# Another order of the passes of a down projection, with one chunk of token blocks loaded and summed twice

## The chip, the cores and the metric

The kernel runs on the 8 cores of one Trainium2 chip, one launch. Each core computes 1024 of the 8192 token rows (4 sequences of 2048 tokens, two cores to a sequence). No core talks to another. The metric is the time of the slowest core in microseconds.

## The reference, cut to what matters

One layer: attention and a gated feed-forward part, each between layer norms and with a residual. The change is in the last product and what follows it.

```python
x = x + layernorm(attention(layernorm(x)))
# feed-forward, int32 weights of 0..255, one scale for each output row
g = layernorm(x) @ ((Wg - 128) * gate_scale[:, None]).T
u = layernorm(x) @ ((Wu - 128) * up_scale[:, None]).T
h = silu(g) * u                                       # 8192 hidden columns
y = h @ ((Wd - 128) * down_scale[:, None]).T          # 2048 columns
out = x + layernorm(y)
```

The down projection of one core is 1024 tokens x 8192 x 2048 columns, in bf16 with fp32 accumulation.

## The kernel before

Attention, its output projection and the gate and up products come first (to about 1443 us); the change doesn't touch them. They leave the hidden rows h as 16 units of 512 hidden columns: four units in SBUF, and 12 (STORED) written to a DRAM scratch, hscr.

**Passes.** The down projection is cut into 4 chunks of 2048 hidden columns (four units each, UNIT_SETS) and 2 halves of 1024 output columns. One chunk with one half is a pass; there are 8 (NPASS), and pass i has chunk i // 2 and half i % 2. The last one, pass 7 (FULL), has code of its own. A pass is a Strassen-Winograd product of 2 x 2 blocks: 7 products instead of 8 in the order STEPS_D = 1, 5, 6, 3, 7, 2, 4, each over 4 token blocks of 128 (two halves p of a step, two blocks each) with 8 matmuls of 128 x 128 by 512 columns a block. So a pass has 7 x 4 x 8 = 224 matmuls. After each half step TensorE increments dn; VectorE then reads two banks of PSUM (`read`, L1698) and adds them into an fp32 accumulator in SBUF, `acc(c, q, t)`, with q the quarter of 512 output columns (q = 0, 1 are half 0; q = 2, 3 half 1) and t the token tile of 128. Step k of a pass waits for the reads of step k - 2.

**Operands of a pass.** The token side of a chunk has four loaded blocks, A11, S3, A22, A12 (S3's place first holds A21), and four sums on VectorE (`s_sum`, L1657): S1 = A21 + A22, S2 = S1 - A11, S4 = A12 - S2, S3 = A11 - A21. The weight side of a pass has four loads (`down_load`, POOL, int32 cast to bf16 on the way), a subtraction of 128 on ScalarE for each, and four sums T1 to T4 on VectorE (`t_sum`, L1634). Products 5 and 6 need S1 and S2, product 3 needs S4, product 7 needs S3 and T3, product 4 needs T4. The token blocks serve both passes of a chunk. All blocks sit in fixed places and are handed on by name: what held one block of chunk u holds another of chunk u + 1 (HEIRS_H, `heir`), likewise for weights by pass (HEIRS_W).

**Order on the engines.** Each engine runs its own list in program order. The table `plan` says behind which read of which pass VectorE makes which sum. In the even passes S4 and S3 of the chunk and T3, T4 stand behind the reads of steps 0 and 1. In the odd passes S1 and S2 of the next chunk stand behind the second reads of steps 5 and 6, with T1 and T2 behind the first reads. SyncE loads A11, S3, A22, A12 of chunk u in pass 2u - 1, one behind each of the steps 0 to 3 (L521), two DMAs of 512 KB each; then dsc_b, the down scales spread over the partitions, and the first residual tile. POOL loads the weights of pass i + 1 in pass i, one block behind each of the steps 0 to 3.

**The end.** Half 0 is finished in pass 6. POOL then multiplies its 16 tiles by the down scales (`scale`, L690), from step 4 of pass 6 into pass 7, before it takes part in pass 7. VectorE makes the layer norm statistics of each scaled tile (`first_half`, L1720): five at the end of pass 6, eleven spread over pass 7. Pass 7 goes by token block g = 0 to 3, all products of a block before the next one: 1, 5, (4 of g - 1), 6, 3, 2, 7. Product 6 accumulates onto product 1 in the same bank and so waits until VectorE has read C11 there (`last_read`, "s1"), product 7 likewise for C12 ("s2"). VectorE reads (`last_read`, L1768), scales half 1 (`scaled`), makes its statistics (`second_half`) and finishes a tile (`finish`); ScalarE normalizes it (`final`), and POOL issues a DMA that adds it onto the residual in the output (`accumulate`) for six of the eight tiles. The last two are added on VectorE (`residual`) and written by SyncE.

Of the kernel before, what the change touches and what calls it, by code (L numbers as in the profile page):

```python
# [13 lines left out]
OP = mybir.AluOpType  # L14
# [9 lines left out]
NP = 8  # L24
# [364 lines left out]

UNIT_SETS = [[11, 12, 13, 14], [0, 1, 2, 3], [4, 5, 6, 7], [8, 9, 10, 15]]
NPASS = 8
FULL = NPASS - 1

# [45 lines left out]
def sp_program(c, e):  # L441
    s = c.s

    def xt(t):

        e.wait_ge(s.ln_done, t + 1)

        e.wait_ge(s.v_mm, t - FS + 1)
        if t >= NK + FS:
            e.wait_ge(s.own_cp, t - NK - FS + 1)  # L450
        e.dma_start_transpose(out=c.fm[t % FS].rearrange("p (d o) -> p d o", d=16),
                              in_=c.l1[t % 2]).then_inc(s.xt_in[t % 2], 16)

    for t in range(NX):
        if t == XS:

            e.wait_ge(s.wk_in[2], 16)
        if t == NK:

            e.wait_ge(s.wv_in[2], 16)  # L460
        if t >= XS:
            e.wait_ge(s.ln_done, t - XS + 1)
        e.dma_start(out=c.xt[t % XS], in_=c.xb[t * 128:(t + 1) * 128, :]).then_inc(s.x_in[t % XS], 16)
        if t == 0:
            e.dma_start(out=c.eye_f[:], in_=c.eye).then_inc(s.eye_in, 16)
        if t == XS:
            e.dma_start(out=c.kcos_s, in_=c.kcos).then_inc(s.const_in, 16)
            e.dma_start(out=c.ksin_s, in_=c.ksin).then_inc(s.const_in, 16)
        if t == NK:
            e.dma_start(out=c.kT[64:65, :], in_=c.ones).then_inc(s.ones_in, 16)  # L470
            e.dma_start(out=c.qcos_s[:], in_=c.qcos).then_inc(s.const_in, 16)
            e.dma_start(out=c.qsin_s[:], in_=c.qsin).then_inc(s.const_in, 16)
            e.dma_start(out=c.mask_s[:], in_=c.mask).then_inc(s.const_in, 16)
        if t - XS >= NK:
            xt(t - XS)
    for t in range(NX - XS, NX):
        xt(t)


    for g in range(NG):  # L480
        if g >= 2:

            e.wait_ge(s.s_mm, 36 * (g - 1))
        elif g == 0:

            e.wait_ge(s.own_cp, NX - NK)
        for hf in range(2):
            e.wait_ge(s.q_rot, g * 2 + hf + 1)
            e.dma_start_transpose(out=c.qT128[g % 2][:, hf * 2048:(hf + 1) * 2048].rearrange("p (a t) -> p a t", a=16),
                                  in_=c.qrot[g][:, hf].rearrange("p h t r -> p (h t r)")).then_inc(s.q_in[hf], 16)  # L490


    for hf in range(2):
        e.wait_ge(s.q_in[hf], 16 * NG)
    e.dma_start(out=c.xo[0], in_=c.xown[0:128, :]).then_inc(s.xo_in[0], 16)
    e.wait_ge(s.pv_mm, NST)
    e.dma_start(out=c.xo[1], in_=c.xown[128:256, :]).then_inc(s.xo_in[1], 16)
    for p in range(NP):
        e.wait_ge(s.x2_add, p + 1)
        e.dma_start(out=c.out[p * 128:(p + 1) * 128, :], in_=c.ap[p % 2]).then_inc(s.x2_st[p % 2], 16)  # L500
        if p + 2 < NP:
            e.dma_start(out=c.xo[p % 2], in_=c.xown[(p + 2) * 128:(p + 3) * 128, :]).then_inc(s.xo_in[p % 2], 16)

        e.wait_ge(s.l3_done, p + 1)
        e.dma_start_transpose(out=c.ln3.rearrange("p (d o) -> p d o", d=16)[:, :, p * 128:(p + 1) * 128],
                              in_=c.l3[p % 2]).then_inc(s.l3_in[p % 2], 16)


    for n, unit in enumerate(STORED):
        e.wait_ge(s.h_done, 8 * (unit + 1))  # L510
        at = (unit % 10) * 4096
        rows = c.hslot[:, at:at + 4096].rearrange("p (b t) -> p b t", b=4)
        for r in range(2):
            e.dma_start(out=c.hscr[n, r].rearrange("p (b t) -> p b t", b=4),
                        in_=rows[:, :, r * 512:(r + 1) * 512]).then_inc(s.hs_st[n], 16)


    for u in range(1, 4):
        for n, name in enumerate(QUARTERS):

            e.wait_ge(s.dn, 14 * (2 * u - 1) + 2 * n + 2)  # L521
            r, k = {"A11": (0, 0), "S3": (1, 0), "A22": (1, 1), "A12": (0, 1)}[name]
            for x in range(2):
                at = STORED.index(UNIT_SETS[u][2 * k + x])
                e.wait_ge(s.hs_st[at], 32)
                e.dma_start(out=token_block(c, u, name)[:, 4 * x:4 * x + 4, :],
                            in_=c.hscr[at, r].rearrange("p (b t) -> p b t", b=4)).then_inc(s.h_in[n], 16)

    for k in range(2):
        e.dma_start(out=c.dsc_b[k], in_=c.dsc[:, k * 1024:(k + 1) * 1024].partition_broadcast(128)).then_inc(s.dq_in[k], 16)  # L530
    for k in range(2):
        e.wait_ge(s.x2_st[k], 4 * 16)
    for n in range(NP - NACC):
        t = TILES[NACC + n]
        if n:
            e.wait_ge(s.ac_st[0], 16)
        e.dma_start(out=c.xr[n], in_=c.out[t * 128:(t + 1) * 128, :].rearrange("p (q r) -> p q r", q=4)).then_inc(s.xr_in[n], 16)
    for n in range(NP - NACC):
        t = TILES[NACC + n]
        for hf in range(2):  # L540
            e.wait_ge(s.out_add, 2 * n + hf + 1)
            e.dma_start(out=c.out[t * 128:(t + 1) * 128, hf * 1024:(hf + 1) * 1024].rearrange("p (q r) -> p q r", q=2),
                        in_=c.xr[n][:, 2 * hf:2 * hf + 2]).then_inc(s.out_st, 16)
    for n in range(NACC):
        e.wait_ge(s.ac_st[n], 16 if TILES[n] < 4 else 32)
    e.wait_ge(s.out_st, 4 * 16)
# [5 lines left out]
def pool_program(c, e):  # L552
    s = c.s
# [93 lines left out]
    def down_load(i, name):  # L647

        q, k = {"B11": (0, 0), "T3": (1, 0), "B22": (1, 1), "B21": (0, 1)}[name]
        for x in range(2):  # L650
            e.dma_start(out=weight_block(c, i, name)[:, x * 2048:(x + 1) * 2048],  # L651
                        in_=c.wd_p[2 * (i % 2) + q, UNIT_SETS[i // 2][2 * k + x]]).then_inc(
                            s.wd_in[4 * (i % 2) + BLOCKS.index(name)], 16)

    for n in range(NGRP):
# [15 lines left out]
        sums(n)  # L671


    for i in range(FULL):
        for n, name in enumerate(BLOCKS):

            e.wait_ge(s.dn, 14 * i + 2 * n + 2)
# [9 lines left out]
        into = target(c, 1, "C21" if name == "s4" else "C22", g, 1)  # L687
        e.tensor_tensor(out=into, in0=into, in1=c.stage[n % 2], op=OP.add).then_inc(s.pool_add, 1)

    def scale(n):  # L690

        t, q = SCALED[n]
        if t % 4 == 0:
            e.wait_ge(s.rd, 14 * (FULL - 1) + 8 + 2 * (n // 4))
        e.tensor_tensor(out=acc(c, q, t), in0=acc(c, q, t), in1=c.dsc_b[0][:, q * 512:(q + 1) * 512],
                        op=OP.mult).then_inc(s.y_pool, 1)

    def accumulate(n):

        t = TILES[n]  # L700
# [6 lines left out]
            e.dma_start(out=c.out[t * 128:(t + 1) * 128, 1536:2048], in_=acc(c, 3, t),  # L707
                        accum_op=OP.add).then_inc(s.ac_st[n], 16)

    e.wait_ge(s.dq_in[0], 16)  # L710
    for n in range(15):
        scale(n)
    add(0)
    scale(15)
    for g in range(1, 4):
        add(3 * g - 2)
        add(3 * g - 1)
# [11 lines left out]
def pe_program(c, e):  # L729
# [251 lines left out]

    def operands(i, name):

        u = i // 2
        wait = {1: lambda: None,
                5: lambda: (e.wait_ge(s.t_rdy, 4 * i + 1), e.wait_ge(s.s_rdy, 4 * u + 1)),
                6: lambda: (e.wait_ge(s.t_rdy, 4 * i + 2), e.wait_ge(s.s_rdy, 4 * u + 2)),
# [17 lines left out]
    def tile_product(i, name, dst, a):  # L1005
        _, an, bn = DOWN[name]
        for k in range(8):
            ins = e.matmul(dst, token_block(c, i // 2, an)[:, k, a * 128:(a + 1) * 128],  # L1008
                           weight_block(c, i, bn)[:, k * 512:(k + 1) * 512],
                           start=(k == 0 and name in (1, 2, 5)), stop=(k == 7), skip_group_check=True)  # L1010
        return ins
# [316 lines left out]
def dve_program(c, e):  # L1328
# [328 lines left out]
    def s_sum(u, name, b0=0, b1=8):  # L1657
# [6 lines left out]
        else:  # L1664
            for q in {"S1": ("S3", "A22"), "S2": ("A11",), "S4": ("A12",), "S3": ()}[name]:
                e.wait_ge(s.h_in[QUARTERS.index(q)], 32 * u)
            e.wait_ge(s.dn, 14 * (2 * u - 1) + {"S1": 10, "S2": 12, "S4": 14, "S3": 14}[name])
        if name != "S1":
            e.wait_ge(s.s_rdy, 4 * u + {"S2": 1, "S4": 2, "S3": 1}[name])
        if name == "S1":  # L1670
# [27 lines left out]
    def read(i, k, p):  # L1698
# [1 line left out]
        e.wait_ge(s.dn, 14 * i + 2 * k + p + 1)  # L1700
        name = STEPS_D[k]
        b = 2 * p + (4 if DOWN[name][0] == "O" else 0)
        into = target(c, i % 2, READS_D[name], 2 * p, 2)

        if k == 3:
            e.wait_ge(s.rd, 14 * i + 4 + p + 1)
# [17 lines left out]

    plan = {}
    for i in range(NPASS):
        u = i // 2
        if i == 0:
            plan[(0, 0, 0)] = [("S", 0, "S2"), ("Z", 0, "B21")]
            plan[(0, 0, 1)] = [("S", 0, "S4")]  # L1730
            plan[(0, 1, 0)] = [("T", 0, "T3")]
            plan[(0, 1, 1)] = [("S", 0, "S3")]
            plan[(0, 2, 0)] = [("T", 0, "T4")]
        elif i % 2 == 0:
            plan[(i, 0, 0)] = [("S", u, "S4")]
            plan[(i, 0, 1)] = [("T", i, "T3")]
            plan[(i, 1, 0)] = [("S", u, "S3")]
# [4 lines left out]
        if i < FULL:  # L1742
            plan[(i, 5, 0)] = [("T", i + 1, "T1")]
            plan[(i, 6, 0)] = [("T", i + 1, "T2")]
            if i % 2:
                plan[(i, 5, 1)] = [("S", u + 1, "S1")]
                plan[(i, 6, 1)] = [("S", u + 1, "S2")]
    plan[(FULL - 1, 5, 1)] = [("J", n, "") for n in (0, 1, 2)]
    plan[(FULL - 1, 6, 1)] = [("J", n, "") for n in (3, 4)]

    for i in range(FULL):
        if i == 1:
# [79 lines left out]
    for g in range(4):  # L1832
        last_read(g, "s1")
        if g == 0:
            t_sum(FULL, "T3")
            t_sum(FULL, "T4")
        else:
            scaled(g - 1, 2)
            scaled(g + 3, 3)
# [1 line left out]
            second_half(g + 3, 3)  # L1841
            finish(g - 1)
        last_read(g, "s2")
        if g < 3:
            first_half(5 + g)
        last_read(g, "z2")
        scaled(g, 3)
        if g:
# [1 line left out]
            second_half(g, 3)  # L1850
            last_read(g, "y")
            second_half(g + 3, 2)
            first_half(11 + g)
            finish(g + 3)
            if g < 3:
                first_half(9 + g)
        else:
            second_half(g, 3)
            first_half(8)
            last_read(g, "y")  # L1860
            first_half(9)
    first_half(15)
    scaled(3, 2)
    scaled(7, 3)
    second_half(3, 2)
# [91 lines left out]
```

## Time and profile before

| | us |
|---|---|
| runs of the kernel | 1875.97 median of 3 (1875.07 to 1876.04) |
| the profiled execution | 1872.51 |
| its span on the slowest core (core 1) | 1871.0 |
| spans of the eight cores | 1856.5 to 1871.0 |
| busy on core 1: TensorE, VectorE, ScalarE, GpSimd | 1772.6, 1201.0, 1044.7, 570.1 |
| the down stage's 1792 matmuls (L1008), busy | 389.4 |
| what TensorE idles just before them | 6.1 |

The span is the time from the first to the last instruction of a core. "Idle before" is time in which an engine stood still ahead of an instruction, and the releaser is the instruction that ended it. PE is TensorE, DVE VectorE, ACT ScalarE, POOL GpSimd, SP SyncE; a q behind a name is that engine's sequencer. Times in the rows are counted from the start of the span.

### The profile page before, as it was taken

Reading aid. Unit: us, or ns where it says so; the run is one execution under the profiler, and the core shown is the slowest. Engines: PE = TensorE matmul, PEld = TensorE weight load, DVE = VectorE, ACT = ScalarE, POOL = GpSimd, SP = SyncE. Lnnn points to the kernel's source line nnn. Section 1 sums busy time; section 2 is a strip of 40 time slices with the busy share of each in tenths; the row PEclk is TensorE's granted clock in tenths of the full one; section 3 lists DMA queues with packets and bytes.
Section 4 is the critical chain, followed back from the end, with each engine's and each line's share of the span. In section 5 each row is a group of like instructions: output and inputs, shape, how many; then the busy total and the mean of one; then the engine's idle time right before and its main releaser. Section 6 shows DMA issues by size and latency. Waiting matters only on the chain.

```text
span 1871.0 us, 28698 instructions; the slowest of 8 cores (1856.5 to 1871.0 us)
## 1 busy us (share of the span) xinstructions
PE 1772.6 (95%) x9188; PEld 871.0 (47%) x9188; DVE 1201.0 (64%) x1802; ACT 1044.7 (56%) x1201; POOL 570.1 (30%) x773
## 2 busy tenths in 40 slices
PE   4899999999989999999999999999999999999993
PEld 2345666666534444444444444444444444444441
DVE  5786887888647875555555555555556756575684
ACT  3452888888972136666666666666664333231333
POOL 1010333333330004444444444444444000000272
PEclk9999999999999999999999999999999999999997
DMA  9872323334196645556666555554457585756728
GB/s 206 203 186 55 58 46 69 69 69 69 46 159 192 183 99 103 106 108 113 113 113 111 105 109 108 110 90 91 91 90 117 109 180 90 164 106 147 169 30 173
DMA packets 135042, 213.06 MB, mean 114 GB/s; under 512 B 78033, under 2 KB 96849, under 8 KB 128881
## 3 DMA queue, kind: packets, MB, share of 16 engines
q0 software_dynamic: 34096, 128.01, 40.8%
q1 hardware_dynamic: 100802, 83.22, 16.2%
q8 instruction: 79, 1.29, 0.3%
q14 instruction: 65, 0.53, 0.1%
HBM read 285.13 MB, written 29.36 MB: 168 GB/s over the span
## 4 chain that ended last, share of the span: by engine, by line
PE 84%; DMA 6%; ACT 3%; issue 3%; DVE 3%; POOL 0%; DVEq 0%; ACTq 0%; SPq 0%; POOLq 0%
PE ps L976 40%; PE ps L1008 17%; PE ps L894 6%; PE ps L854 6%; PE ps L874 5%; PE ps L811 4%; PE ps L763 3%; DMA slab<-hscr 3%; ACT slab L1178 2%; PE ps L750 2%; DMA slab<-xb 1%; DMA slab<-wk_p 1%; DMA slab<-wv_p 1%; PE ps L921 0%; PE ps L772 0%
## 5 line engine op out<-in xcount | busy, mean ns | idle before, releaser
L976 PE MATMUL ps<-slab 128*128 128x512 bf16 x3472 | 749.9, 379 | 1.6 <-ACT slab L1233 1.6
L976 PEld LDWEIGHTS ps<-slab 128*128 128x128 bf16 x3472 | 339.6, 98 | 411.7 <-issue 2.6
L1008 PE MATMUL ps<-slab 128*128 128x512 bf16 x1792 | 389.4, 380 | 6.1 <-DVE slab L1712 2.3
L1233 ACT COPY slab<-ps 128x512 f32<-128x512 f32 x310 | 180.2, 585 | 215.2 <-PE ps L976 214.4
L1178 ACT ACTIVATE slab<-ps 128x1024 bf16<-128x1024 f32 (+1 forms) x288 | 274.6, 976 | 40.2 <-PE ps L854 36.5
L1008 PEld LDWEIGHTS ps<-slab 128*128 128x128 bf16 x1792 | 175.4, 98 | 219.9 <-issue 11.2
L1225 ACT ACTIVATE slab<-slab,qt 128x2048 bf16<-128x2048 bf16 x124 | 241.6, 1995 | 53.8 <-DMA slab<-wg_p 33.6
L1276 ACT ACTIVATE slab<-slab,qt 128x4096 bf16<-128x4096 bf16 x28 | 103.9, 3710 | 238.0 <-DMA slab<-wd_p 238.0
L598 POOL TENSOR_TENSOR slab<-slab,mask_s 128x128 bf16<-128x128 bf16 (+1 forms) x320 | 120.8, 388 | 265.7 <-ACT slab L1178 264.4
L1577 DVE TENSOR_TENSOR slab<-ps,slab 128x512 f32<-128x512 f32 x62 | 42.9, 691 | 217.8 <-PE ps L976 208.5
L854 PE MATMUL ps<-slab 65*128 65x512 bf16 (+7 forms) x768 | 165.3, 316 | 17.3 <-ACT slab L1178 16.8
L1714 DVE TENSOR_TENSOR slab<-ps,slab 128x1024 f32<-128x1024 f32 x82 | 100.3, 1223 | 103.9 <-PE ps L1008 102.8
L874 PE MATMUL ps<-slab 128*128 128x512 bf16 (+7 forms) x768 | 165.0, 316 | 1.3 <-POOL slab L598 1.2
L639 POOL TENSOR_TENSOR slab<-slab 128x512 f32<-128x512 f32 x62 | 109.6, 1768 | 168.4 <-ACT slab L1233 168.3
L811 PE MATMUL ps<-slab 128*128 128x256 bf16 x1024 | 147.5, 272 | 4.7 <-DVE qt L1376 4.7
L651 POOL DMA_DIRECT2D slab<-wd_p x64 | 34.4, 543 | 300.0 <-PE ps L1008 191.3
L1484 DVE RECIPROCAL slab<-ps 64x512 f32<-64x512 f32 x32 | 107.4, 3355 | 8.2 <-PE ps L874 7.1
L811 PEld LDWEIGHTS ps<-slab 128*128 128x128 bf16 x1024 | 93.8, 97 | 40.6 <-issue 6.0
L642 POOL TENSOR_TENSOR slab<-slab 128x512 f32<-128x512 f32 x62 | 79.1, 1276 | 108.5 <-ACT slab L1233 108.5
L894 PE MATMUL ps<-slab 128*128 128x512 bf16 x512 | 110.7, 379 | 0.0
L854 PEld LDWEIGHTS ps<-slab 65*128 65x128 bf16 x768 | 68.8, 97 | 60.0 <-issue 36.7
L874 PEld LDWEIGHTS ps<-slab 128*128 128x128 bf16 x768 | 66.4, 97 | 53.8 <-issue 3.3
(136 smaller groups left out, 1808.0 us busy)
## 6 DMA issues: line engine op xcount, KB each, us to landing
slab<-wg_p POOLq DMA_DIRECT2D x64, 512.0 KB, 8.2
slab<-wu_p POOLq DMA_DIRECT2D x64, 512.0 KB, 7.9
slab<-wd_p POOLq DMA_DIRECT2D x64, 512.0 KB, 10.1
slab<-xb SPq DMA_DIRECT2D x16, 1024.0 KB, 7.3
hscr<-slab SPq DMA_DIRECT2D x24, 512.0 KB, 10.6
slab<-hscr SPq DMA_DIRECT2D x24, 512.0 KB, 20.8
slab<-wq_p POOLq DMA_DIRECT2D x8, 1024.0 KB, 9.0
slab<-xown SPq DMA_DIRECT2D x8, 1024.0 KB, 7.6
```

What stands on the lines that cost most here:

```text
L598: ins = e.tensor_tensor(out=view, in0=view, in1=c.mask_s[:, None, :].broadcast_to((128, n, 64)), op=OP.mult)
L639: own.inc(e.tensor_tensor(out=cp[3], in0=cp[3], in1=cp[4], op=OP.add))
L811: ins = e.matmul(bank(c, q_bank(g, p))[:, 0:256], c.xown_t[:, dm * 1024 + p * 128:dm * 1024 + (p + 1) * 128], c.wq[g % 2][:, dm * 256:(dm ...
L854: ins = e.matmul(bank(c, 2 * (i % 2) + b)[:, off:off + n], c.kT[:, g * 2048 + cc * 128:g * 2048 + (cc + 1) * 128], c.qT[g % 2][:, at:at + ...
L874: ins = e.matmul(bank(c, 4 + ch)[:, q0 - ch * 512:q0 - ch * 512 + n], c.v[:, vcol:vcol + 128], c.p[i % PS][:, b * 512 + off:b * 512 + off ...
L894: return e.matmul(bank(c, (p * 4 + j) % 6), c.attT[:, dm * 1024 + p * 128:dm * 1024 + (p + 1) * 128], c.wo[j][:, dm * 512:(dm + 1) * 512], ...
L976: ins = e.matmul(bank(c, chain_bank(n, name)), weight(n, wn)[:, k * 128:(k + 1) * 128], tokens(tn, k), start=(k == 0 and m not in AFTER), ...
L1008: ins = e.matmul(dst, token_block(c, i // 2, an)[:, k, a * 128:(a + 1) * 128], weight_block(c, i, bn)[:, k * 512:(k + 1) * 512], start=(k ...
L1178: e.activation(out=c.p[i % PS][:, c0:c1], in_=bank(c, 2 * (i % 2), 2)[:, c0:c1], func=ACT.Exp, bias=0.0, scale=1.0).then_inc(s.exp_done, 1)
L1225: e.activation(out=w, in_=w, func=ACT.Identity, bias=c.zpv, scale=1.0).then_inc(s.w_z, 1)
L1233: e.copy(out=c.cp[n % 2][m], in_=bank(c, chain_bank(n, PRODUCTS[m][0]))).then_inc(s.copied, 1)
L1484: own.inc(e.reciprocal(out=c.rden[nr:nr + 64, 0:512], in_=bank(c, 4)[dr:dr + 64, :]))
```

## The change

The passes get a list of chunks (GEN) and a list of halves (COLS) in place of i // 2 and i % 2. The order of (chunk, half) was (0,0) (0,1) (1,0) (1,1) (2,0) (2,1) (3,0) (3,1); it is now (0,0) (0,1) (1,0) (1,1) (2,0) (3,0) (3,1) (2,1). So half 0 is complete after pass 5. The blocks of the third chunk are needed by passes 4 and 7, which don't follow one another; they are loaded from hscr and summed a second time, as a fifth entry of UNIT_SETS. FIRST lists the passes that begin a set of token blocks: 0, 2, 4, 5, 7.

- Token blocks are loaded in the passes 1, 3, 4 and 6 (before: 1, 3 and 5), and each load also waits until the four sums of the set before are made. S1 and S2 of a set are made at the end of the pass before it (1, 3, 4, 6), S4 and S3 in its first pass (2, 4, 5, 7).
- The loads of dsc_b stand ahead of the fifth set's loads.
- POOL's 16 scales stand behind its weight loads of pass 5 and ahead of those of pass 6. All 16 statistics of half 0 stand in pass 6, two behind each of the first eight reads.
- In the last pass S4, S3 and T4 take new places in VectorE's order; the eleven statistics are gone from it.

```diff
-UNIT_SETS = [[11, 12, 13, 14], [0, 1, 2, 3], [4, 5, 6, 7], [8, 9, 10, 15]]
+UNIT_SETS = [[11, 12, 13, 14], [0, 1, 2, 3], [4, 5, 6, 7], [8, 9, 10, 15], [4, 5, 6, 7]]
+GEN = [0, 0, 1, 1, 2, 3, 3, 4]
+COLS = [0, 1, 0, 1, 0, 0, 1, 1]
+FIRST = [GEN.index(u) for u in range(5)]
+LAST0 = 5
...
-    for u in range(1, 4):
+    for u in range(1, 5):
+        if u == 4:
+            for k in range(2):
+                e.dma_start(out=c.dsc_b[k], in_=c.dsc[:, k * 1024:(k + 1) * 1024].partition_broadcast(128)).then_inc(s.dq_in[k], 16)
         for n, name in enumerate(QUARTERS):
-            e.wait_ge(s.dn, 14 * (2 * u - 1) + 2 * n + 2)
+            e.wait_ge(s.dn, 14 * (FIRST[u] - 1) + 2 * n + 2)
+            e.wait_ge(s.s_rdy, 4 * u - 4 + {"A11": 4, "S3": 4, "A22": 4, "A12": 4}[name])
...
-                        in_=c.wd_p[2 * (i % 2) + q, UNIT_SETS[i // 2][2 * k + x]]).then_inc(
+                        in_=c.wd_p[2 * COLS[i] + q, UNIT_SETS[GEN[i]][2 * k + x]]).then_inc(
...
     for i in range(FULL):
+        if i == LAST0 + 1:
+            e.wait_ge(s.dq_in[0], 16)
+            for n in range(2 * NP):
+                scale(n)
         for n, name in enumerate(BLOCKS):
...
-            e.wait_ge(s.rd, 14 * (FULL - 1) + 8 + 2 * (n // 4))
+            e.wait_ge(s.rd, 14 * LAST0 + 8 + 2 * (n // 4))
...
-    e.wait_ge(s.dq_in[0], 16)
-    for n in range(15):
-        scale(n)
     add(0)
-    scale(15)
...
-            if i % 2:
+            if i + 1 in FIRST:
                 plan[(i, 5, 1)] = [("S", u + 1, "S1")]
                 plan[(i, 6, 1)] = [("S", u + 1, "S2")]
-    plan[(FULL - 1, 5, 1)] = [("J", n, "") for n in (0, 1, 2)]
-    plan[(FULL - 1, 6, 1)] = [("J", n, "") for n in (3, 4)]
+    for n in range(16):
+        plan.setdefault((FULL - 1, n // 4, n // 2 % 2), []).append(("J", n, ""))
...
     for g in range(4):
         last_read(g, "s1")
         if g == 0:
+            s_sum(GEN[FULL], "S4")
             t_sum(FULL, "T3")
-            t_sum(FULL, "T4")
...
         last_read(g, "s2")
-        if g < 3:
-            first_half(5 + g)
+        if g == 0:
+            s_sum(GEN[FULL], "S3")
         last_read(g, "z2")
         scaled(g, 3)
         if g:
...
-            first_half(11 + g)
             finish(g + 3)
-            if g < 3:
-                first_half(9 + g)
         else:
+            t_sum(FULL, "T4")
             second_half(g, 3)
-            first_half(8)
             last_read(g, "y")
-            first_half(9)
-    first_half(15)
```

## Rows read from the trace of the kernel before

**Rows 1.** Spans and granted clocks of the cores.
```profile
core 0: 1856.5 us, clock 0.990
core 1: 1871.0 us, clock 0.987
```
**Rows 2.** TensorE's timeline, down stage, core 1: start, us, instructions, idle before.
```profile
1442.77 96.86 PE L1008 MATMUL ps<-slab 128*128 128x512 bf16 x448
1541.93 98.54 PE L1008 MATMUL ps<-slab 128*128 128x512 bf16 x448 [2.31 <-DVE slab L1712]
1641.08 96.85 PE L1008 MATMUL ps<-slab 128*128 128x512 bf16 x448 [0.60 <-DVE slab L1714]
1739.19 51.96 PE L1008 MATMUL ps<-slab 128*128 128x512 bf16 x240 [1.26 <-DVE slab L1714]
1791.52 5.34 PE L1008 MATMUL ps<-slab 128*128 128x512 bf16 x24 [0.36 <-DVE slab L1780]
1798.39 39.87 PE L1008 MATMUL ps<-slab 128*128 128x512 bf16 x184 [1.54 <-DVE slab L1780]
```
**Rows 3.** TensorE's timeline, down stage, core 0.
```profile
1440.66 342.04 PE L1008 MATMUL ps<-slab 128*128 128x512 bf16 x1552
```
**Rows 4.** VectorE's timeline where the chunk changes, and S3 of pass 4.
```profile
1538.36 2.29 DVE L1671 TENSOR_TENSOR slab<-slab 128x4096 bf16<-128x4096 bf16 x1 [4.24 <-DMA slab<-hscr]
...
1654.18 2.28 DVE L1675 TENSOR_TENSOR slab<-slab 128x4096 bf16<-128x4096 bf16 x1
...
1735.62 2.29 DVE L1671 TENSOR_TENSOR slab<-slab 128x4096 bf16<-128x4096 bf16 x1 [3.20 <-DMA slab<-hscr]
1737.83 1.22 DVE L1714 TENSOR_TENSOR slab<-ps,slab 128x1024 f32<-128x1024 f32 x1
...
1742.30 2.28 DVE L1673 TENSOR_TENSOR slab<-slab 128x4096 bf16<-128x4096 bf16 x1
1744.49 1.22 DVE L1714 TENSOR_TENSOR slab<-ps,slab 128x1024 f32<-128x1024 f32 x1
```
**Rows 5.** Passes 5 to 7: stretch, its us, busy time of each engine, clock, DMA share.
```profile
1689.50:1737.90 48.40, 48.40 (x225) 21.76 (x223) 24.95 (x19) 11.13 (x3) 4.22 (x8) 1.00 0.82 186
1739.20:1787.60 48.40, 48.40 (x225) 21.98 (x226) 35.92 (x25) 18.56 (x6) 21.21 (x20) 1.00 0.55 107
1787.60:1838.30 50.70, 48.76 (x225) 21.57 (x223) 43.08 (x67) 20.82 (x33) 32.84 (x23) 1.00 0.53 81
```
**Rows 6.** The chain that ended last, at the third change of chunk.
```profile
1710.85 24.61 DMA slab<-hscr
```
**Rows 7.** Stretches of the tail as in rows 5, and VectorE's last instruction.
```profile
1820.00:1830.00 10.00, 10.00 (x48) 4.58 (x47) 8.55 (x17) 4.96 (x7) 5.63 (x5) 1.00 0.95 162
...
1850.00:1860.00 10.00, 0.00 (x0) 0.00 (x0) 1.40 (x3) 0.00 (x0) 0.00 (x0) 0.50 1.09 278
...
1850.66 0.75 DVE L1828 SCALAR_TENSOR_TENSOR slab<-slab,rstd 128x512 f32<-128x512 f32 x1
```
**Rows 8.** POOL's timeline: eleven of the sixteen scales.
```profile
1775.43 20.07 POOL L695 TENSOR_TENSOR slab<-slab 128x512 f32<-128x512 f32 x11 [1.82 <-DVE slab L1714]
```
**Rows 9.** VectorE's statistics as a group in pass 7: busy us, mean ns.
```profile
L1718 DVE BATCH_NORM_STATS2 qt<-slab 128x6 f32<-128x512 f32 x24 | 15.8, 682 | 0.1
```
**Rows 10.** VectorE's timeline: T2, T3 and T4 of pass 7.
```profile
1785.49 2.96 DVE L1648 TENSOR_TENSOR slab<-slab 128x4096 bf16<-128x4096 bf16 x1
1791.29 3.08 DVE L1651 TENSOR_TENSOR slab<-slab 128x4096 bf16<-128x4096 bf16 x1
1794.30 3.35 DVE L1654 TENSOR_TENSOR slab<-slab 128x4096 bf16<-128x4096 bf16 x1
```
**Rows 11.** Stretches behind the gap of 2.31 us, columns as in rows 5.
```profile
1542.00:1544.00 2.00, 2.00 (x7) 0.77 (x7) 2.00 (x2) 0.33 (x1) 0.00 (x0) 0.69 0.00 0
1544.00:1546.00 2.00, 2.00 (x6) 0.76 (x5) 2.00 (x2) 0.00 (x0) 0.00 (x0) 0.50 0.00 0
```

More of the change, by code:

```diff
@@ L527, in sp_program @@
                             in_=c.hscr[at, r].rearrange("p (b t) -> p b t", b=4)).then_inc(s.h_in[n], 16)
-    for k in range(2):
-        e.dma_start(out=c.dsc_b[k], in_=c.dsc[:, k * 1024:(k + 1) * 1024].partition_broadcast(128)).then_inc(s.dq_in[k], 16)
     for k in range(2):
@@ L671, in pool_program, with scale @@
         sums(n)
+    def scale(n):
+        t, q = SCALED[n]
+        if t % 4 == 0:
+            e.wait_ge(s.rd, 14 * LAST0 + 8 + 2 * (n // 4))
+        e.tensor_tensor(out=acc(c, q, t), in0=acc(c, q, t), in1=c.dsc_b[0][:, q * 512:(q + 1) * 512],
+                        op=OP.mult).then_inc(s.y_pool, 1)
     for i in range(FULL):
+        if i == LAST0 + 1:
+            e.wait_ge(s.dq_in[0], 16)
+            for n in range(2 * NP):
+                scale(n)
         for n, name in enumerate(BLOCKS):
@@ L688, in add @@
         e.tensor_tensor(out=into, in0=into, in1=c.stage[n % 2], op=OP.add).then_inc(s.pool_add, 1)
-    def scale(n):
-        t, q = SCALED[n]
-        if t % 4 == 0:
-            e.wait_ge(s.rd, 14 * (FULL - 1) + 8 + 2 * (n // 4))
-        e.tensor_tensor(out=acc(c, q, t), in0=acc(c, q, t), in1=c.dsc_b[0][:, q * 512:(q + 1) * 512],
-                        op=OP.mult).then_inc(s.y_pool, 1)
     def accumulate(n):
@@ L982, in operands @@
     def operands(i, name):
-        u = i // 2
+        u = GEN[i]
         wait = {1: lambda: None,
@@ L1007, in tile_product @@
         for k in range(8):
-            ins = e.matmul(dst, token_block(c, i // 2, an)[:, k, a * 128:(a + 1) * 128],
+            ins = e.matmul(dst, token_block(c, GEN[i], an)[:, k, a * 128:(a + 1) * 128],
                            weight_block(c, i, bn)[:, k * 512:(k + 1) * 512],
@@ L1666, in s_sum @@
                 e.wait_ge(s.h_in[QUARTERS.index(q)], 32 * u)
-            e.wait_ge(s.dn, 14 * (2 * u - 1) + {"S1": 10, "S2": 12, "S4": 14, "S3": 14}[name])
+            e.wait_ge(s.dn, 14 * (FIRST[u] - 1) + {"S1": 10, "S2": 12, "S4": 14, "S3": 14}[name])
         if name != "S1":
@@ L1702, in read @@
         b = 2 * p + (4 if DOWN[name][0] == "O" else 0)
-        into = target(c, i % 2, READS_D[name], 2 * p, 2)
+        into = target(c, COLS[i], READS_D[name], 2 * p, 2)
         if k == 3:
@@ L1726, in dve_program @@
     for i in range(NPASS):
-        u = i // 2
+        u = GEN[i]
         if i == 0:
@@ L1733, in dve_program @@
             plan[(0, 2, 0)] = [("T", 0, "T4")]
-        elif i % 2 == 0:
+        elif i in FIRST:
             plan[(i, 0, 0)] = [("S", u, "S4")]
```

## The prediction

> **What bounds the kernel now.** I read the spans of the cores first, then TensorE's timeline over the down stage, a table by pass, VectorE's timeline at a change of chunk and in the last pass, and then the DMAs of the tail. Times marked E+ are counted from the moment when TensorE would end a pass without a gap.
>
> The slowest core sets the metric, and core 1 ends 14.5 us behind core 0 [rows 1]. On core 1 TensorE is all but unbroken: two passes take 96.85 us, so one takes 48.4, and what it loses are gaps of 2.31, 0.60 and 1.26 us ahead of passes 2, 4 and 6, and of 0.36 and 1.54 us early in pass 7 [rows 2]. A product of one tile (8 matmuls) is a 28th of a pass, 1.73 us. The first three stand where the chunk changes; the last two are waits for VectorE within the first token block (g=0) of the last pass. Core 0 has none of the first three: its matmuls run 342.04 us without a gap [rows 3].
>
> How a change of chunk loses time is to be seen in [rows 4]. S1 of the new chunk waits 3.20 us for the DMA from hscr and starts at 1735.62, 2.3 us before the pass ends (1641.08 + 96.85 = 1737.93, [rows 2]). The last two reads of the pass are queued behind it, and TensorE's next pass needs the first of them. The blocks are late since a pass that loads them has its DMA engines busy for 0.82 of the time, and one without them 0.55 [rows 5]; the landing that S1 waited for took 24.61 us [rows 6].
>
> The last pass is worked tile by tile: TensorE needs at E+1.7, E+3.5 and so on what it needs at E+7, E+14 in another pass. There VectorE is busy 43.08 of 50.7 us [rows 5], and behind TensorE's end comes a tail in which the DMA engines are full (shares 0.95 from 1820 to 1830 and 1.09 from 1850 to 1860) [rows 7].
>
> **The change, part by part.** *No change of chunk ahead of pass 6, one ahead of pass 5 instead.* The removed gap is 1.26 us on core 1. The new one: in pass 4 the load of A11 waits for this chunk's S3 sum, which stands behind a read of step 1. In pass 4 that sum ends at 1656.46 [rows 4], 15.4 us behind the pass's start at 1641.08 [rows 2]; the end of step 0 (6.9 us) was enough before, so A11 goes 8.5 us later. If DMA work is only put off while the weight loads use the engines, S1's blocks land at the same time, and the gap is again 1.26. Bounds: nothing (as on core 0 [rows 3]), and 2.31, the largest gap in core 1's rows [rows 2], plus 1.7 for the clock, see below. I take 1.26, the nearest row, so this part sums to 0. The Trainium skill ("DMA: Bandwidth & Descriptors", Queues, rings and completion order) says that each DMA engine goes round its queues packet by packet; by that rule the weights of the other queue use the 8.5 us, and the gap would be the same 1.26; were the two queues served one after the other, A11's 8.5 us would reach S1, and the gap would be over 8. The shares of [rows 5] agree with the first, though no row shows this order of loads.
>
> *Scales (16 on POOL) and first-half statistics (16 on VectorE) move.* Eleven scales take 20.07 us, up to 1795.5 [rows 8], 8 us into pass 7; all sixteen now begin at step 4 of pass 5 and end 8 to 10 us into pass 6. They are now ahead of the loads for pass 7 on POOL's queue; the first of these (B11) goes about 2 us late, needed only at step 5: 0. Statistics cost 0.68 us each [rows 9]. In pass 6 four a step, with two reads of 1.22 and T3 or T4, put VectorE at 7.5 to 8.2 us in steps 0 and 1 against 6.9 of TensorE. TensorE waits for the reads of two steps back, so a lag of 2 us is covered, and step 2 has no sum: 0. Eleven statistics leave pass 7 and five leave the end of pass 6.
>
> *A change of chunk now stands ahead of the last pass.* This is the term that decides. S2 takes the place of two statistics behind the last read, and S4 and S3 come into g=0. I lay VectorE's order over the times of [rows 4], with E = 1737.93 there: S1 at E-2.3, the two reads and T2 as they stand, S2 at E+4.4, and the next instruction at E+6.6 (the row of 1744.49). That instruction is now the read of C11 (0.68 us), on which TensorE's product 6 waits. TensorE has finished products 1 and 5 at E+3.5 and goes on at E+7.3: a gap of 3.9 us. From there:
> S4 ends at E+9.5, and product 3 starts then (product 6 ended at E+9.1);
> T3 ends at E+11.7, the read of C12 at E+12.3, S3 at E+14.5;
> product 7 needs S3 and starts at E+14.55.
> Before, E was 1739.19 + 48.4 = 1787.6 and product 7 started at 1798.39 [rows 2], E+10.8. The term is 14.55 - 10.8 = +3.8 us. Sums are taken at 2.28 [rows 4] and not at 2.96 to 3.35 [rows 10], which they took beside the scales on POOL. T4 (2.3) stands behind the next read and the scaling; product 4 asks for it at E+18, when it is ready. Bounds: if the blocks land before S1's turn, all of VectorE is 3.1 us earlier and product 7 starts at E+11.45, +0.65; if S1 starts at E-1.3, as it did ahead of pass 2 (1538.36 [rows 4] against 1442.77 + 96.86 = 1539.63 [rows 2]), +4.8.
>
> *The clock.* After the gap of 2.31 us the granted clock was 0.69 and 0.50 for four microseconds, that is down to 1.2 GHz [rows 11], and these two passes took 98.54 instead of 96.85: 1.7 us. After the gaps of 1.54 and 1.26 no such loss shows [rows 2]. The new gap of 3.9 us would fall into this. Here the loss is covered: product 6 then ends by E+10.8, product 3 at E+12.5, product 2 at E+14.3, and product 7 still waits for S3 at E+14.55. The Trainium skill ("TensorE: Matmul & The Clock Gate", Part 1) has activity release the gate and idleness close it; the sum by it is the one above, and [rows 11] agree.
>
> *The rest of pass 7 and the tail.* VectorE has eleven statistics less in pass 7. Most of them fill time in which it would wait for TensorE. One (0.6 us from start to start, as an estimate from its 0.68) stands ahead of the aggregate of the second tile written out, and three in VectorE's last stretch, which ends at 1850.66 + 0.75 [rows 7], 13 us behind TensorE's last matmul (1798.39 + 39.87, [rows 2]), so it is VectorE's own backlog. The DMA engines are full from about the second output transfer on [rows 7], so what comes off the end lies between 0.6 and 1.8. I take 0.6, since full DMA engines take up what is issued sooner. The loads of dsc and of the first residual tile keep their distance from the ends of passes: 0.
>
> **Sum:** 0 + 0 + 3.8 - 0.6 = +3.2 us. The profiled execution took 1872.51 (span 1871.0 and 1.5 around it), so 1875.7 there; the median shown is 1875.97, 3.5 above the profiled one, so 1875.97 + 3.2 = 1879.2.
>
> **Rivals.**
> *Blocks in time.* S1 does not wait in pass 6. Then +0.65 for product 7, 0 to 1.26 saved ahead of pass 5, 0.6 of the tail: -0.6, about 1875.4. For it: core 0; against it: core 1, the slowest, lost time at each of three changes of chunk [rows 2].
> *VectorE is the bound of the last pass (the other side).* Its work there falls by 11 x 0.68 = 7.5 and by 0.7 + 0.8 + 1.1 = 2.6 of what the sums beside POOL took over 2.28 [rows 10], and rises by two sums of 2.3 and by 0.9 (S2 for two statistics): -4.6 us. If VectorE's total decides, the end comes 4.6 sooner, 1871.4. It decides only where VectorE never waits and S3 isn't on TensorE's path; VectorE idles 7.6 us of the 50.7 [rows 5], which speaks against it.
> *Both gaps grow.* A11 late reaches S1 of the chunk ahead of pass 5, the gap there passes 2.31 and the clock falls: 2.31 + 1.7 - 1.26 = +2.8; and the last-pass term is at its bound of 4.8. Then 2.8 + 4.8 - 0.6 = +7.0, 1883.0. For it: gaps of 2.31 did occur on this very core.
>
> **How the numbers follow.** Forecast (+3.2, itself between 1877.5 and 1881) 0.5; blocks in time 0.2; both gaps grow 0.2; VectorE the bound 0.1. The range takes in all but the last and a little beyond the third for costs off both bounds: 1873.5 to 1885. A change of 0.2% (3.75 us) is about what a measurement tells from none, and the forecast lies just below it. Its upper part, some 0.23, and the third case are slower: 0.43; the rest of it and the second are same: 0.47; faster 0.1.
>
> **What would show it.** Right: no gap of TensorE ahead of pass 6, one near 1.3 us ahead of pass 5; in pass 7 a gap of about 4 us before product 6, caused by the read of C11, and another before product 7; a start of product 7 near E+14.5; a granted clock below 1 right behind the first; sums at 2.3 us. VectorE's idle time at S1 of the last change is the size to watch. Wrong: blocks that land before VectorE asks; a gap over 3 us ahead of pass 5; or a tail that comes in by much more than 1 us behind TensorE's last matmul.

## The result and the profile after

The changed kernel takes 1882.73 us (median of 7 runs) against 1877.3 for the kernel before in the same runs; the ratio is 1.0035, 95% interval 1.0025 to 1.0046, about 6.6 us slower. Of both kernels some runs, up to 2192 us, were disturbed; they are in the medians and not in the ratio. On the same chip as the last experiments the ratio was 1.0036 (1.0022 to 1.0049).

Line numbers after are those before plus 8 in the lines shown. Core 1 is followed below, so that its rows can be laid beside those of before; the slowest core is now core 5. The spans of the three slowest cores, which answer to [rows 1]:

```profile
core 1: 1878.5 us, clock 0.988
core 3: 1878.9 us, clock 0.986
core 5: 1881.2 us, clock 0.987
```

TensorE's timeline in the down stage, core 1, the columns of [rows 2]:

```profile
1444.05 96.86 PE L1016 MATMUL ps<-slab 128*128 128x512 bf16 x448
1543.66 98.41 PE L1016 MATMUL ps<-slab 128*128 128x512 bf16 x448 [2.76 <-DVE slab L1720]
1643.41 48.51 PE L1016 MATMUL ps<-slab 128*128 128x512 bf16 x224 [1.34 <-DVE slab L1722]
1694.74 100.31 PE L1016 MATMUL ps<-slab 128*128 128x512 bf16 x464 [2.82 <-DVE slab L1722]
1800.04 6.71 PE L1016 MATMUL ps<-slab 128*128 128x512 bf16 x24 [4.99 <-DVE slab L1788]
1807.34 39.87 PE L1016 MATMUL ps<-slab 128*128 128x512 bf16 x184 [0.59 <-DVE slab L1683]
```

The gap ahead of pass 6 is gone. One of 2.82 us stands ahead of pass 5, and two ahead of products 6 and 7 of the first token block in pass 7. The row of 1694.74 holds passes 5 and 6 and products 1 and 5 of pass 7 without a gap, so E, the end of pass 6, is 1694.74 + 96.85 = 1791.59, and product 7 starts at E+15.75 (before: E+10.8).

VectorE's timeline on core 1 shows what pass 7 waits for. First the S1 of pass 5's set, then the last change of chunk, the counterpart of [rows 4] and [rows 10]:

```profile
1691.17 2.29 DVE L1679 TENSOR_TENSOR slab<-slab 128x4096 bf16<-128x4096 bf16 x1 [4.76 <-DMA slab<-hscr]
...
1790.08 2.29 DVE L1679 TENSOR_TENSOR slab<-slab 128x4096 bf16<-128x4096 bf16 x1 [3.99 <-DMA slab<-hscr]
1792.29 1.22 DVE L1722 TENSOR_TENSOR slab<-ps,slab 128x1024 f32<-128x1024 f32 x1
1793.42 2.28 DVE L1656 TENSOR_TENSOR slab<-slab 128x4096 bf16<-128x4096 bf16 x1
1795.62 1.22 DVE L1722 TENSOR_TENSOR slab<-ps,slab 128x1024 f32<-128x1024 f32 x1
1796.76 2.53 DVE L1681 TENSOR_TENSOR slab<-slab 128x4096 bf16<-128x4096 bf16 x1
1799.21 0.68 DVE L1788 TENSOR_TENSOR slab<-ps,slab 128x512 f32<-128x512 f32 x1
1799.81 2.28 DVE L1685 TENSOR_TENSOR slab<-slab 128x4096 bf16<-128x4096 bf16 x1
1802.01 2.28 DVE L1659 TENSOR_TENSOR slab<-slab 128x4096 bf16<-128x4096 bf16 x1
1804.21 0.68 DVE L1788 TENSOR_TENSOR slab<-ps,slab 128x512 f32<-128x512 f32 x1
1804.81 2.28 DVE L1683 TENSOR_TENSOR slab<-slab 128x4096 bf16<-128x4096 bf16 x1
```

VectorE has no idle time from S1 (1790.08) to S3 (1804.81): read, T2, read, S2, read of C11, S4, T3, read of C12, S3. TensorE's product 6 follows the read of C11 (1799.21), product 7 follows S3. S1 of the last set waits 0.7 us (core 4) to 4.75 us (core 3) for its blocks, and the gaps before product 6 differ with it.

The same core by stretches, the columns of [rows 5]: pass 4, pass 6, pass 7 up to product 7.

```profile
1643.40:1691.90 48.50, 48.49 (x224) 21.82 (x224) 31.37 (x21) 13.78 (x4) 4.22 (x8) 1.00 0.81 169
...
1743.20:1791.60 48.40, 48.40 (x226) 21.91 (x224) 34.82 (x34) 16.12 (x5) 13.16 (x13) 1.00 0.85 176
1791.60:1807.30 15.70, 10.16 (x40) 3.99 (x38) 15.70 (x11) 0.59 (x1) 1.26 (x1) 0.89 0.15 62
```

Pass 6, which now loads token blocks too, has its DMA engines at a share of 0.85, against 0.55 before [rows 5].

POOL's timeline, with the first addition of pass 7 and the first output transfer:

```profile
1795.88 1.26 POOL L708 TENSOR_TENSOR slab<-slab 128x512 f32<-128x512 f32 x1 [23.34 <-ACT slab L1293]
...
1819.50 1.24 POOL L716 DMA_DIRECT2D out<-slab  x1 [2.90 <-ACT slab L1312]
```

The spans of core 1, 1871.0 and 1878.5, differ by 7.5 us, which come from these places (core by core these sizes differ: on core 5 the gap ahead of pass 2, where nothing was changed, is 3.88 us):

| | us | forecast |
|---|---|---|
| the stage starts later (1444.05 against 1442.77), nothing of the change | +1.3 | |
| ahead of passes 2 and 4, where nothing was changed (gaps 2.76, 1.34 against 2.31, 0.60; clock) | +1.0 | |
| gap ahead of pass 5, less the one ahead of pass 6 | +1.6 | 0 |
| product 7 of pass 7 at E+15.75, not E+10.8 | +4.95 | +3.8 |
| from TensorE's end to the span's end, 31.3 against 32.7 | -1.4 | -0.6 |

The last row says little: over the eight cores this distance is 26.5 to 32.7 us before and 24.9 to 31.3 after, with the same median of 27.8.

### The profile page after: what moved, and what is told of

It reads as the page before. It is cut to its first block, busy times and chain, and to the rows that moved or that the text cites. A ratio compares the mean times of both kernels' runs of the same rounds, so it can differ in the third digit from the quotient of the medians.

```text
span 1881.2 us, 28749 instructions; the slowest of 8 cores (1860.2 to 1881.2 us)
## 1 busy us (share of the span) xinstructions
PE 1774.8 (94%) x9188; PEld 871.5 (46%) x9188; DVE 1223.7 (65%) x1806; ACT 1040.4 (55%) x1201; POOL 571.0 (30%) x773
## 4 chain that ended last, share of the span: by engine, by line
PE 81%; DMA 8%; ACT 4%; DVE 3%; issue 3%; POOL 0%; DVEq 0%; SPq 0%; ACTq 0%; POOLq 0%
PE ps L984 40%; PE ps L1016 16%; PE ps L902 6%; PE ps L862 6%; PE ps L882 5%; PE ps L819 4%; DMA slab<-hscr 4%; ACT slab L1186 2%; PE ps L771 2%; PE ps L758 2%; DMA slab<-xb 1%; DMA slab<-wk_p 1%; DMA slab<-slab 1%; DMA slab<-wv_p 1%; PE ps L780 0%
## 5 line engine op out<-in xcount | busy, mean ns | idle before, releaser
L862 PE MATMUL ps<-slab 65*128 65x512 bf16 (+7 forms) x768 | 165.3, 316 | 17.3 <-ACT slab L1186 16.8
```

What stands on the lines that cost most here:

```text
L862: ins = e.matmul(bank(c, 2 * (i % 2) + b)[:, off:off + n], c.kT[:, g * 2048 + cc * 128:g * 2048 + (cc + 1) * 128], c.qT[g % 2][:, at:at + ...
```

## The experiments

Each ratio is to the kernel before on the same chip, with its 95% interval.

**Blocks of the fifth set not loaded** (two runs).

```diff
-        for n, name in enumerate(QUARTERS):
+        for n, name in enumerate(QUARTERS if u < 4 else ()):
...
-                e.wait_ge(s.h_in[n], 32 * u)
+                e.wait_ge(s.h_in[n], 32 * min(u, 3))
```

> The changed kernel without the loads of the fifth set of token blocks (8 DMAs of 512 KB in pass 6); the four sums of that set are still made, from whatever lies in the buffers, so the part of the product in pass 7 that uses them is left out of the result. Theory (the late blocks and VectorE's queue in token block g=0 of the last pass add up): S1 does not wait, the gap before product 6 falls from 5.0 to about 0.8 us, product 7 starts 11.5 us behind the end of pass 6 instead of 15.7, and the time is 4 us under the changed kernel's, ratio to before about 1.0015. Rival (the sums alone cost it, the blocks' lateness is hidden): product 7 still near 15 us, ratio 1.0035.

> The changed kernel without the loads of the fifth set (the four sums of it take what lies in the buffers), once more and now beside the changed kernel. Theory: product 7 starts 12.7 us behind the end of pass 6 against 15 to 16 on the slow cores with the loads; 3 us less than the changed kernel, a difference of 0.0015 in the ratio. Rival: no difference.

> The changed kernel as it is, on the same chip as the run beside it. Theory: ratio to before 1.0035 as measured first.

Measured: 1.0030 (1.0018 to 1.0042) both times, and 1.0036 (1.0022 to 1.0049) for the changed kernel beside the second. TensorE's timeline of the second, core 3:

```profile
1692.64 101.99 PE L1016 MATMUL ps<-slab 128*128 128x512 bf16 x464 [2.50 <-DVE slab L1722]
1795.45 1.89 PE L1016 MATMUL ps<-slab 128*128 128x512 bf16 x8 [0.82 <-DVE slab L1788]
1797.89 3.61 PE L1016 MATMUL ps<-slab 128*128 128x512 bf16 x16 [0.55 <-DVE slab L1685]
1803.83 39.87 PE L1016 MATMUL ps<-slab 128*128 128x512 bf16 x184 [2.32 <-DVE slab L1683]
```

The gap before product 6 is 0.82 us on every core, as forecast. Products 1 and 5 end at 1692.64 + 101.99 = 1794.63, so E is 1791.2 and product 7 starts at E+12.7, not 11.5. The rows of S4 and T3 on VectorE and of POOL's first addition name the rest:

```profile
1795.22 2.28 DVE L1685 TENSOR_TENSOR slab<-slab 128x4096 bf16<-128x4096 bf16 x1
1797.42 3.35 DVE L1659 TENSOR_TENSOR slab<-slab 128x4096 bf16<-128x4096 bf16 x1
...
1795.46 3.17 POOL L708 TENSOR_TENSOR slab<-slab 128x512 f32<-128x512 f32 x1 [23.34 <-ACT slab L1293]
```

T3 took 3.35 us and not 2.28, and POOL's first addition of pass 7 ran beside it; in the kernel before, this addition waited behind the scales. The Trainium skill ("SBUF — State Buffer", SBUF: two separate sides) has VectorE with two SBUF inputs and a GpSimd instruction that reads SBUF share one pair of ports, which the one that starts first keeps for its whole instruction while the other waits. The rows agree: the addition began during S4 and ended 1.2 us (about its own length alone, 1.26) behind T3's start, and T3 took 1.07 us longer. In the changed kernel measured beside this run, product 7 starts at E+14.5 to E+15.8 on the four slow cores, so 1.8 to 3.1 us there are late blocks. The time does not settle it: the difference of 0.0006 lies within both intervals, and only the traces show it; 0.0015 had been expected.

**A11 late** (the kernel before, pass 5: A11 waits for the fifth half step, 17.3 us into the pass; S3, next in the queue, goes 3.5 us later with it).

```diff
-            e.wait_ge(s.dn, 14 * (2 * u - 1) + 2 * n + 2)
+            e.wait_ge(s.dn, 14 * (2 * u - 1) + (5 if (u, name) == (3, "A11") else 2 * n + 2))
```

> The kernel before with one wait changed: in pass 5 the load of A11 (and with it what is queued behind it) waits for the third half step, 17.3 us into the pass instead of 6.9. Theory A (the gap of 2.8 us ahead of pass 5 in the changed kernel comes from A11 going late, behind the S3 sum): the gap ahead of pass 6 grows from 1.3 to about 2.5 to 3.5 us on the slow cores, S1 waits about 5 us, and cores 0, 2 and 4 get a gap too; time +1.5 us, ratio 1.0008. Theory B (the weight loads of the other queue use the time, and the gap in the changed kernel has another cause, such as the pass before it having loads too): the gap stays at 1.3 us and the ratio at 1.000.

Measured: 1.0002 (0.9978 to 1.0026), too wide to tell. TensorE's timeline, core 1:

```profile
1741.27 51.96 PE L1008 MATMUL ps<-slab 128*128 128x512 bf16 x240 [2.92 <-DVE slab L1714]
```

and VectorE's, the same core:

```profile
1737.70 2.29 DVE L1671 TENSOR_TENSOR slab<-slab 128x4096 bf16<-128x4096 bf16 x1 [4.86 <-DMA slab<-hscr]
```

The gap ahead of pass 6 is 1.6 to 3.7 us on all eight cores, where the kernel before has 1.2 to 1.5 on three cores and none on the others. The traces bear theory A out: a load that starts late reaches the next pass, though weight loads run beside it, and by less than the delay: 10 us later at the start, 1.7 us more at S1 (4.86 us of wait on core 1, 3.20 before).

**Another order of loads: S3, A22, A11, A12**, in both kernels.

```diff
+LOADS = ("S3", "A22", "A11", "A12")
-        for n, name in enumerate(QUARTERS):
+        for name in LOADS:
+            n = QUARTERS.index(name)
```

> The kernel before with the token blocks loaded in another order: S3, A22, A11, A12 instead of A11, S3, A22, A12, each no earlier than before. S1 needs only S3 and A22; A11 is first needed by S2. Theory (the gaps at changes of chunk are S1 waiting for A22, third in the queue): S1 does not wait or waits under 1 us, the gaps of 2.3, 0.6 and 1.3 us and the loss of clock behind the first (1.7 us) go away, -4 to -6 us on core 1, ratio 0.997. Rival (the DMA engines are full, so what is asked for last lands as late whatever the order, and S2 or S4 now waits instead): the gaps stay within 1 us of what they are, ratio 0.999 to 1.001.

> The changed kernel with the same order of loads, S3, A22, A11, A12. In pass 4 A11 no longer holds up the queue. Theory: gaps ahead of passes 2, 4 and 5 go, product 7 starts about 11.5 to 12 us behind the end of pass 6 instead of 15.7; 4 changes of chunk give back 10 us of the slow cores, time about 1873, ratio 0.998, still above the kernel before with the same order by 1 us. Rival (lands as late whatever the order): ratio 1.0035 as without it.

Measured: 0.9976 (0.9967 to 0.9986) for the kernel before with it, 1.0002 (0.9991 to 1.0012) for the changed one. TensorE's timeline of the first, core 5:

```profile
1443.57 193.55 PE L1010 MATMUL ps<-slab 128*128 128x512 bf16 x896
1638.05 148.65 PE L1010 MATMUL ps<-slab 128*128 128x512 bf16 x688 [0.93 <-DMA slab<-hscr]
1787.07 5.34 PE L1010 MATMUL ps<-slab 128*128 128x512 bf16 x24 [0.37 <-DVE slab L1782]
1793.95 39.87 PE L1010 MATMUL ps<-slab 128*128 128x512 bf16 x184 [1.54 <-DVE slab L1782]
```

and of the second, core 6:

```profile
1639.04 145.20 PE L1018 MATMUL ps<-slab 128*128 128x512 bf16 x672 [0.62 <-DMA slab<-hscr]
1784.77 3.61 PE L1018 MATMUL ps<-slab 128*128 128x512 bf16 x16 [0.53 <-DMA slab<-hscr]
1790.62 1.89 PE L1018 MATMUL ps<-slab 128*128 128x512 bf16 x8 [2.24 <-DVE slab L1790]
1793.51 3.61 PE L1018 MATMUL ps<-slab 128*128 128x512 bf16 x16 [1.00 <-DVE slab L1687]
1798.57 39.87 PE L1018 MATMUL ps<-slab 128*128 128x512 bf16 x184 [1.45 <-DVE slab L1685]
```

The gaps at the changes of chunk fall to 1.1 us or less and now wait for A11 itself: S1 was late because its second block was third in the queue. The changed kernel gains 0.0033, but stays 0.0026 (4.9 us) behind the other, where 1 us had been expected (0.998), with no gap ahead of pass 5 any more. What is left stands in pass 7: 2.24 + 1.00 + 1.45 us on core 6. Product 7 starts at E+13.3 to E+14.3 on the eight cores and not at the 11.5 to 12 expected: S1 of the last set still waits 1.6 to 2.5 us, and S4 takes 2.8 us beside POOL's addition.

**The four sums of the fifth set left out** (the changed kernel with the new load order; the products that would wait for the sums wait for the loads alone).

```diff
-            s_sum(GEN[FULL], "S4")
-            if i + 1 in FIRST:
+            if i + 1 in FIRST and i + 1 < FULL:
                 plan[(i, 5, 1)] = [("S", u + 1, "S1")]
                 plan[(i, 6, 1)] = [("S", u + 1, "S2")]
...
-        if g == 0:
-            s_sum(GEN[FULL], "S3")
```

> The changed kernel with the load order S3, A22, A11, A12, without the four sums S1, S2, S4, S3 of the fifth set (their part of the product in pass 7 is left out of the result); its loads are still made, and the 16 scales and statistics stay in pass 6. Theory (the four sums in VectorE's queue cost the 4.8 us by which the changed order is slower with either load order): product 7 starts about 8.7 us behind the end of pass 6, 4.7 us sooner than with the sums, TensorE has no gap over 0.5 us, ratio to before 0.9965 to 0.9975. Rival (the second load of 4 MB costs through DMA or memory): ratio stays above 0.999.

Measured: 0.9972 (0.9960 to 0.9983). TensorE's timeline, core 1:

```profile
1443.75 386.94 PE L1021 MATMUL ps<-slab 128*128 128x512 bf16 x1792
```

All 1792 matmuls of the stage come without one gap on core 1; the largest gap on any core is 0.92 us. The sums account for what the changed order costs with this load order (1.0002 against 0.9972, 5.6 us): without them it stands at the 0.9976 of the kernel before with the same load order, within the intervals. The loads by themselves cost nothing that shows.

**What moving the scales and statistics can give** (the kernel before with the new load order; the last eleven of each are left out).

```diff
-    for n in range(15):
+    for n in range(5):
         scale(n)
     add(0)
-    scale(15)
...
     def first_half(n):
+        if n >= 5:
+            return
```

> The kernel before with the load order S3, A22, A11, A12 and with the last eleven scales on POOL and the last eleven first-half statistics on VectorE left out altogether (these tiles stay unscaled and the layer norm lacks their statistics). It shows the most that moving this work out of pass 7 can give. Theory (moved statistics and scales are worth what they hold up: T2, T3, T4 without POOL beside them, then 0.6 to 1.8 us of the tail): product 7 starts 2 us sooner, the tail shrinks by 0.6 to 1.8 us, ratio to before 0.996 against 0.9976 with the work. Rival (this work is hidden and POOL's contention too): 0.9976. Rival (VectorE's total decides pass 7): -10 us, 0.992.

Measured: 0.9973 (0.9963 to 0.9983), against 0.9976 with all of this work. The intervals nearly coincide: to leave this work out altogether gives nothing that the time can tell. It was not wholly hidden, though. The gap before product 7 falls from 1.54 to 0.70 us on every core, and the first output transfer goes out 1.5 us sooner (median of the eight cores); an effect of that size on the time is below what these intervals resolve. The 0.992 of a last pass bound by VectorE's total is ruled out.

**T4 later, and the first transfer sooner or later** (all on the kernel before with the new load order; the one with tile 0 early has T4 later too).

```diff
-            t_sum(FULL, "T4")
...
+            t_sum(FULL, "T4")
             second_half(g, 3)
             first_half(8)
             last_read(g, "y")
```

> The kernel before with the load order S3, A22, A11, A12 and with T4 moved, in the first token block of pass 7, from behind T3 to behind the scaling of that block, the place that it has in the changed kernel. Theory (product 7 waits 1.54 us because T4 stands ahead of the read of C12): that wait goes, TensorE is done 1.5 us sooner, and about as much comes off the time: ratio to before 0.9968, against 0.9976 without the move. Rival (the tail is set by full DMA engines or by VectorE's backlog): the wait goes, but the time stays at 0.9976.

```diff
             last_read(g, "y")
+            scaled(0, 2)
+            second_half(0, 2)
+            finish(0)
             first_half(9)
```

> The kernel before with the load order S3, A22, A11, A12 and T4 behind the scaling, and with tile 0 finished in token block 0 instead of block 1 (its last scaling, statistics and aggregate right behind the read of its last quarter; its normalization on ScalarE and its transfer on POOL moved up to match). The first output transfer is issued 4 to 6 us sooner. Theory A (the end stands about 59 us behind the issue of the first output transfer, as the DMA engines are the tail's bound from there): 3 to 5 us come off, ratio to before about 0.996. Theory B (the engines are full only from the second transfer on): up to 1.5 us come off through the residual load behind the first transfer, ratio 0.9975.

```diff
         add(3 * g - 2)
+        if g == 2:
+            accumulate(0)
         add(3 * g - 1)
...
-        accumulate(2 * g - 2)
+        if g >= 2:
+            accumulate(2 * g - 2)
```

> The kernel before with the load order S3, A22, A11, A12 and with the transfer of tile 0 issued on POOL behind one more addition, at the start of token block 2: some 7 us later, with nothing else moved. TensorE's end stays where it is. Theory A (the end follows the first transfer): +5 to +7 us over the 0.9976 of the kernel with this load order, ratio about 1.001. Theory B (it follows the second one, or TensorE's end): 0 to +3 us, ratio 0.9976 to 0.999.

Measured: 0.9981 (0.9971 to 0.9991), 0.9958 (0.9944 to 0.9972) and 0.9993 (0.9982 to 1.0003). POOL's timelines, the first and second output transfer; T4 later, core 5:

```profile
1805.99 1.24 POOL L706 DMA_DIRECT2D out<-slab  x1 [4.57 <-ACT slab L1306]
1813.75 1.32 POOL L706 DMA_DIRECT2D out<-slab  x1
```

Tile 0 early, core 5:

```profile
1805.38 1.24 POOL L706 DMA_DIRECT2D out<-slab  x1 [6.82 <-ACT slab L1290]
1818.55 1.33 POOL L706 DMA_DIRECT2D out<-slab  x1
```

First transfer late, core 1:

```profile
1809.05 1.23 POOL L706 DMA_DIRECT2D out<-slab  x1
1814.17 1.32 POOL L706 DMA_DIRECT2D out<-slab  x1
```

Set side by side, one execution of each kernel, in us from the start of the core's down stage; the first three columns are medians of the eight cores, the last is the least and the greatest of the eight:

| kernel | TensorE's end | first transfer | span's end | from the transfer to the end |
|---|---|---|---|---|
| before | 391.7 | 363.9 | 420.1 | 54.4 to 60.6 |
| changed | 399.4 | 371.7 | 427.1 | 52.6 to 59.0 |
| load order | 389.4 | 361.5 | 416.6 | 54.2 to 59.0 |
| load order, T4 later | 388.1 | 361.8 | 418.4 | 54.6 to 59.4 |
| the same, tile 0 early | 391.1 | 359.4 | 415.9 | 53.7 to 57.5 |
| load order, first transfer late | 389.6 | 365.9 | 420.9 | 52.1 to 59.8 |
| load order, eleven scales and statistics left out | 388.2 | 360.0 | 416.0 | 53.1 to 60.8 |
| changed, load order | 392.7 | 365.0 | 421.7 | 54.8 to 59.8 |
| the same without the four sums | 387.1 | 358.8 | 415.0 | 53.9 to 59.1 |

From one kernel to another the end goes with the first transfer, to within 1 to 2 us (T4 later: the transfer 0.3 us later, the end 1.8), and TensorE's end does not order the kernels: with tile 0 early TensorE is done 3.0 us later than with T4 later alone, and the end comes 2.5 us sooner; with the first transfer alone held back by 4.4 us, TensorE's end and the second transfer within 0.2 us of where they were, the end goes back by 4.3. The times agree in sign and in rough size: 0.9981 to 0.9958 (4.3 us) and 0.9976 to 0.9993 (3.2 us). Of the forecasts, the one of T4 later (0.9968) did not come: TensorE's wait went, and the time stayed. The issue moved by less than expected (2.4 us sooner, not 4 to 6; 4.4 later, not 7), and the late transfer cost less than either the issue or the 1.001 expected. Within one kernel the distance from the transfer to the end varies by 4 to 8 us between cores, so it gives the way that the end moves, not a figure to forecast a core's end from. The residual load of the last tile, which waits for the first transfer to land, moves with it; which of the two carries the effect is open. Tile 0 early is faster than both kernels of this case, by 0.42% against the one before.

## Why the prediction was right or wrong

The time lies in the range (1873.5 to 1885) and on the side that had 0.43, but outside the likeliest case's own 1877.5 to 1881: +3.2 was forecast and about +6.6 came. The mechanism of the largest term was right; the sum was half of what came, since one of the two changes of chunk was put at nothing and the other too low.

- *A change of chunk ahead of the last pass, +3.8.* Right in kind: the order of VectorE's list, the product that waits, and the instruction that it waits for are as forecast. It measured +4.95 on core 1. The mis-sized term is S1's start, taken from [rows 4] as E-2.3; it was E-1.5 (1790.08). Another 0.25 is S2 at 2.53 us beside POOL's addition, which I had counted as free because the scales were gone; without them it only came sooner. The lower bound, E+11.45 with the blocks in time, leaves out the same addition: without the loads product 7 started at E+12.7. Of the other cores, 3 and 5 were at E+15.7 or more and five lay at E+12.9 to E+14.8.
- *The gap ahead of pass 5, taken as 1.26 and so as no change.* Wrong: 2.82. I had the engines spend the 8.5 us on the weight loads and S1's blocks land as before. The run with A11 late shows the blocks landing later. The lateness came out far below the 8.5 us, but not at zero: S1 waited 4.76 us on core 1, against 3.20 ahead of pass 6 before.
- *The clock.* Right that the loss behind the gap in pass 7 is covered: the granted clock was 0.89 from 1791.6 to 1807.3 and products 6, 3 and 2 took 6.71 us instead of the 5.34 of before, and product 7 still waited 0.59 us for S3. On cores 3 and 5 the passes behind the new gap ahead of pass 5 took 1.8 and 1.7 us longer, as in the third rival; on core 1 they did not (100.31 us for 464 matmuls).
- *Scales and statistics moved, 0 within pass 6.* Right: no gap there, pass 6 in 48.40 us.
- *The tail, -0.6.* Not shown: core 1 has -1.4, but the median of the eight cores from TensorE's end to the span's end is 27.8 us in both kernels, so that the sign on core 1 may be chance. The reason given doesn't stand either: the end moved with the first transfer, not with the work in VectorE's last stretch. The transfer comes 12.2 us behind product 7 after and 12.0 before on core 1, so nothing of the work taken off VectorE reached it.
- *Rivals.* Blocks in time: they were not, on any of the slow cores; core 4, with 0.7 us of wait, came nearest. VectorE the bound of pass 7: refuted by the run without the moved work (0.9973 against 0.9976). Both gaps grow (+7.0, given 0.2): the measured +6.6 is its size, both gaps did grow, and its loss of clock came on cores 3 and 5. This rival, more than the forecast, describes what happened.

The change took out of pass 7 what was all but hidden and put four sums where the list of VectorE had no slack.

## What to carry to other kernels

A tile-by-tile last stage asks for its operands several times sooner than the stages before it, so a set-up step (a load and the sums behind it) that costs little in the middle costs much just ahead of the end (here 5.6 us for four sums of 2.28). In a queue of loads, put the blocks that are summed first at its head. Where the output transfers are the last thing to end, find when the first can be issued and try to shorten that, before taking work from engines that only look busy.

## What the runs showed of the hardware

- VectorE's bf16 sum of 128x4096 takes 2.28 us alone and 2.53 (S2, core 1 after) to 3.35 (T3, core 3 without the fifth load) beside one POOL addition, and that addition 1.26 us alone and up to 3.31 (core 1 before, beside T4).
- From one kernel to another the end moved with the issue of the first accumulating transfer. The end came 52 to 61 us behind that issue over all cores and kernels, with TensorE's end 22 to 36 us ahead of it.
- Behind gaps of 2 to 3.2 us the granted clock fell in some cases (2.31 on core 1 before and 1.98 on core 7 of the changed kernel's second measurement, 1.7 us lost each; 2.78 on core 3 after, 1.8 us) and in others not (2.82 on core 1 after, 2.92 with A11 late, 3.17 on core 7 of the first run without the fifth load).
